# A Flamingo-style block on one core: summed values in place of a matrix of ones, first queries in halves, earlier logits and register loads

## The diff under test

- In even tiles `mix` no longer multiplies V with ones. One matmul of 64 rows and 512 columns adds to every row of the tile the sum of V over the second half of the batch's positions, and only the four products with A remain. The sums come from the context: VectorE adds up 128 positions of each batch (`sum_positions`), one small product with `wh` for each head makes them sums of V (the item `C`, after the last chunk's queries), and ScalarE and VectorE split these into a high and a low part.
- Loads of the third and fourth chunk's context also wait for `ctx_summed`, since the sums read the same buffers.
- The first chunk's queries come in two halves of two tiles (256 columns) each, in banks 0 to 3 and not in the ring.
- The second bank of O is bank 5 and no longer bank 4.
- The logits of tiles 12 and 13 stand in front of the last third of the first up-projection; tile 12's stood behind it, tile 13's behind the first third of the second step's.
- The four values that TensorE loads into registers for the loop stand in front of the last third of step 9's up-projection, not behind that step's down-projection.

```diff
--- before.py
+++ after.py
@@ -100,7 +100,8 @@
 AT_XN = AT_Y + 2048
 AT_XT = AT_XN + 4096
 AT_END = AT_XT + 4096
-AT_TOP = AT_END + 2560
+AT_SEL = AT_END + 2560
+AT_TOP = AT_SEL + 32
 
 
 
@@ -145,6 +146,9 @@
 CHUNK = 4 * P
 CHUNKS = N // CHUNK
 XL = 8
+SUMS = 64
+
+SUM_AT = {(0, 3): (0,), (1, 3): (1, 2), (2, 1): (3,)}
 
 
 def high_piece(nc, keep, act, n):
@@ -211,6 +215,11 @@
     gamma = sb("gamma", [P, D], AT_B + 61952)
     beta = sb("beta", [P, D], AT_B + 64000)
 
+
+    ctx_sums = sb("ctx_sums", [P, HEADS, B], AT_B + 68096)
+    sums = sb("sums", [P, D], AT_B + 66048, F32R)
+    select = sb("select", [P, B], AT_SEL, F32R)
+
     ZT = [sb("ZT_hi", [P, 2, KD, P], AT_Z, F32R), sb("ZT_lo", [P, 2, KD, P], AT_Z + 4096, F32R)]
     QT = sb("QT", [P, HEADS, CHUNK], AT_Z)
     Y = sb("Y", [P, D], AT_Y)
@@ -236,7 +245,7 @@
         return places[:, ROWS + 1:PLACES, :] if c % 2 == 0 else places[:, 0:ROWS, :]
 
     S_bank, ring = banks[0:4], banks[4:8]
-    O_bank, zT_bank, wo_bank = banks[3:5], banks[0:2], (banks[2], banks[6])
+    O_bank, zT_bank, wo_bank = (banks[3], banks[5]), banks[0:2], (banks[2], banks[6])
 
     x_land = [sem(f"x_land{q}") for q in range(XL)]
     x_again = [sem(f"x_again{q}") for q in range(ROWS)]
@@ -253,20 +262,22 @@
     zT_hi, zT_ready, wo_done, x2_ready = sem("zT_hi"), sem("zT_ready"), sem("wo_done"), keep["x2_ready"]
     xn2_ready, xn2T_ready, y_ready = sem("xn2_ready"), keep["xn2T_ready"], sem("y_ready")
     xn2_out, pads_set = keep["xn2_out"], keep["pads_set"]
+    ctx_summed, sums_hi, sums_zero, select_ready = (sem("ctx_summed"), sem("sums_hi"), sem("sums_zero"),
+                                                   sem("select_ready"))
     logits_done = keep["logits_done"]
 
 
     plan = [("T", i) for i in range(4)]
     for c in range(CHUNKS):
         plan += [("Q", c, h) for h in range(HEADS)]
-        plan += [("V", i) for i in range(4)] if c == 0 else []
+        plan += [("V", i) for i in range(4)] if c == 0 else [("C",)] if c + 1 == CHUNKS else []
         for j in range(4):
             plan += [("T", 4 * c + 4 + j)] if c + 1 < CHUNKS else []
             plan += [("W", 4 * c + j)]
             plan += [("V", 4 * c + 4 + j)] if c + 1 < CHUNKS else []
     fill = {item: r for r, item in enumerate(plan)}
     by_act = {item: n + 1 for n, item in enumerate(x for x in plan if x[0] in "QW")}
-    by_dve = {item: n + 1 for n, item in enumerate(x for x in plan if x[0] in "TV")}
+    by_dve = {item: n + 1 for n, item in enumerate(x for x in plan if x[0] in "TVC")}
 
 
     turns = list(range(TILES))
@@ -276,6 +287,9 @@
     turn_of = {slot: n + 1 for n, slot in enumerate(turns)}
 
     def bank_of(item):
+
+        if item[:2] == ("Q", 0):
+            return S_bank[item[2]]
         return ring[fill[item] % 4]
 
     def taken(item):
@@ -297,6 +311,7 @@
         def load_ctx(c):
             if c >= 2:
                 sp.wait_ge(s_done, HEADS * (c - 1))
+                sp.wait_ge(ctx_summed, c - 1)
             sp.dma_start(ctxT(c), io["ctxT"].rearrange("(h p) n -> p h n", p=P)[:, :, c * CHUNK:(c + 1) * CHUNK]
                          ).then_inc(ctx_in[c % 2], 16)
 
@@ -355,6 +370,7 @@
         load_ctx(3)
 
         sp.wait_ge(s_done, HEADS * 3)
+        sp.wait_ge(ctx_summed, CHUNKS)
         for piece in range(EARLY):
             load_first(piece)
         for i in range(ROWS):
@@ -376,6 +392,10 @@
         nc.gpsimd.memset(zeros[:, :], 0.0).then_inc(pad_zero, 1)
         nc.gpsimd.memset(ones[:, :], 1.0).then_inc(ones_set, 1)
         nc.gpsimd.memset(neg_half[:, :], -0.5).then_inc(ones_set, 1)
+        nc.gpsimd.memset(sums[:, :].bitcast(F32), 0.0).then_inc(sums_zero, 1)
+        pool.wait_ge(ident_in, 16)
+        nc.gpsimd.tensor_tensor(select[0:SUMS, :], ident[0:SUMS, 0:B], ident[0:SUMS, SUMS // 2:SUMS // 2 + B],
+                                ALU.add).then_inc(select_ready, 1)
         pool.wait_ge(ones_set, 2)
         for n, slot in enumerate(turns):
             if slot < TILES:
@@ -451,6 +471,10 @@
                 weights_high(wo[0], wo_raw)
                 act.wait_ge(gate_in, 32)
                 nc.scalar.activation(keep["tanh"][:, :], keep["gates"][:, :], ACT.Tanh).then_inc(keep["gates_ready"], 1)
+            if c + 1 == CHUNKS:
+                act.wait_ge(fill_done, fill[("C",)] + 1)
+                act.wait_ge(sums_zero, 1)
+                nc.scalar.activation(sums[0:B, :], bank_of(("C",))[0:B, :], ACT.Copy).then_inc(sums_hi, 1)
             if c + 1 < CHUNKS:
                 for j in range(4):
                     normalise(4 * c + 4 + j)
@@ -506,12 +530,13 @@
                                         start=True, stop=True)
             last.then_inc(fill_done, 1)
 
-        def query(c, h):
-            pe.wait_ge(dve_evac, by_dve[("T", 4 * c + 3)])
+        def query(c, h, first=0, end=CHUNK):
+            pe.wait_ge(dve_evac, by_dve[("T", 4 * c + end // P - 1)])
             for g, (a, b) in enumerate(PARTS):
-                last = nc.tensor.matmul(bank_of(("Q", c, h))[:, :], wwT[a][:, h, :], xnT[b][c % 2][:, h, :],
-                                        start=(g == 0), stop=(g == 2))
-            last.then_inc(fill_done, 1)
+                last = nc.tensor.matmul(bank_of(("Q", c, h))[:, first:end], wwT[a][:, h, :],
+                                        xnT[b][c % 2][:, h, first:end], start=(g == 0), stop=(g == 2))
+            if end == CHUNK:
+                last.then_inc(fill_done, 1)
 
         def gates(i):
             for g, (a, b) in enumerate(PARTS):
@@ -535,12 +560,16 @@
                 pe.wait_ge(*taken(plan[fill[item] - 4]))
 
         def mix(i):
+
+            if i % 2 == 0:
+                nc.tensor.matmul(O_bank[0][:, :], select[0:SUMS, i // 2:i // 2 + 1].to_broadcast([SUMS, P]),
+                                 sums[0:SUMS, :], start=True, stop=False, skip_group_check=True)
             for h in range(HEADS):
-                for tc in range(2):
-                    s0 = (i % 2) * P
-                    weights = AT[:, h, s0:s0 + P] if tc == 0 else AT[:, h, S:S + P] if i % 2 else ones[:, :]
+                for tc in range(1 + i % 2):
+                    weights = AT[:, h, tc * P + (i % 2) * P:tc * P + (i % 2) * P + P]
                     last = nc.tensor.matmul(O_bank[i % 2][:, h * HD:(h + 1) * HD], weights,
-                                            V[:, 2 * (i // 2) + tc, h * HD:(h + 1) * HD], start=(tc == 0), stop=(tc == 1))
+                                            V[:, 2 * (i // 2) + tc, h * HD:(h + 1) * HD], start=(i % 2 == 1 and tc == 0),
+                                            stop=(tc == i % 2), skip_group_check=True)
             last.then_inc(o_done, 1)
 
         def keep_busy(times):
@@ -556,18 +585,30 @@
                              stop=True).then_inc(ww_done, 1)
         keep_busy(7)
         pe.wait_ge(ident_in, 16)
+
         for i in range(4):
             turn_xn(i)
         pe.wait_ge(ww_ready, 1)
+        for half in range(2):
+            for h in range(HEADS):
+                query(0, h, half * S, half * S + S)
         for c in range(CHUNKS):
-            for h in range(HEADS):
-                bank_free(("Q", c, h))
-                query(c, h)
+            if c:
+                for h in range(HEADS):
+                    bank_free(("Q", c, h))
+                    query(c, h)
             if c == 0:
                 pe.wait_ge(wh_in, 16)
                 for i in range(4):
                     bank_free(("V", i))
                     values(i)
+            if c + 1 == CHUNKS:
+                bank_free(("C",))
+                pe.wait_ge(ctx_summed, CHUNKS)
+                for h in range(HEADS):
+                    last = nc.tensor.matmul(bank_of(("C",))[0:B, h * HD:(h + 1) * HD], ctx_sums[:, h, :], wh[:, h, :],
+                                            start=True, stop=True)
+                last.then_inc(fill_done, 1)
             for h in range(HEADS):
                 scores(c, h)
             if c == 0:
@@ -585,7 +626,8 @@
         for t in range(TILES + 4):
             if t < TILES:
                 if t == 0:
-                    pe.wait_ge(ones_set, 2)
+                    pe.wait_ge(dve_evac, len(by_dve))
+                    pe.wait_ge(select_ready, 1)
                     pe.wait_ge(at_ready, HEADS)
                 if t == 1:
                     pe.wait_ge(act_evac, by_act[("W", 12)])
@@ -618,10 +660,6 @@
                         last = nc.tensor.matmul(wo_bank[i % 2][:, :], ZT[a][:, i % 2, k, :], wo[b][:, k, :],
                                                 start=(g == 0 and k == 0), stop=(g == 2 and k == KD - 1))
                 last.then_inc(wo_done, 1)
-            if t == TILES + 3:
-
-                pe.wait_ge(x2_ready, 15)
-                up_span(nc, keep, pe, 0, 2, 0)
             i = t - 7
             if 0 <= i:
                 if i == 0:
@@ -629,6 +667,12 @@
                     pe.wait_ge(act_evac, len(by_act))
```

(35 more changed lines are left out.)

## The program it belongs to

```python
def attention(x, k, v, Wh, wg_w, wo_w, gamma, beta):       # 8 x 256 rows of 512, 4 heads of 128
    Q, K, V = (einsum('bshd,hde->bshe', heads(t), Wh) for t in (x, k, v))   # k and v are the same context
    scores = einsum('bshe,bthe->bhst', Q, K) / sqrt(128)
    A = maximum(abs((scores * Dn[None]).sum(axis=0)), 1.0)  # summed over the batch; Dn is 0 where t > s
    O = einsum('hst,bthe->bshe', A, V).reshape(b, s, dim)   # so A is exactly 1 where t > s
    Y = (O - O.mean(-1)) / sqrt(O.var(-1) + 1e-3) * gamma + beta
    return relu(x @ wg_w) * Y @ wo_w

x = x + tanh(g_xattn) * attention(layernorm(x), ctx, ctx, ...)
xn = layernorm(x)
shared = silu(xn @ sw1.T) * (xn @ sw3.T) @ sw2.T
gates = top2_of(softmax(xn @ wr.T))                          # 8 experts
x = x + tanh(g_ffn) * (shared + sum_over_experts(gates * expert(xn)))
```

## Baseline

| | before |
|---|---|
| time, median of 3 runs | 837.46 us (836.0 to 842.62) |
| profiled execution: its own time | 836.27 us |
| profiled execution: span | 834.5 us |
| TensorE matmul (PE) busy | 822.8 us, 99% |
| VectorE (DVE) busy | 661.6 us, 79% |
| ScalarE (ACT) busy | 251.8 us, 30% |
| GpSimd (POOL) busy | 404.3 us, 48% |
| mean granted TensorE clock | 0.998 |

### One profiled run, no edit

One profiled execution on the slowest core, in us unless ns is written; L12 is line 12 of the kernel. 1 busy time (PEld: TensorE's weight loads), 2 busy tenths in 40 slices (PEclk: granted clock), 3 DMA queues, 4 the chain that ended last, 5 costly groups with the idle time before them and its releaser, 6 DMA issues.

```text
span 834.5 us, 14585 instructions
## 1 busy us (share of the span) xinstructions
PE 822.8 (99%) x4162; PEld 723.6 (87%) x4162; DVE 661.6 (79%) x1483; ACT 251.8 (30%) x569; POOL 404.3 (48%) x488
## 2 busy tenths in 40 slices
PE   7999999999999999999999999999999999999998
PEld 7888888898888888888888888888888888888887
DVE  4554579997495899888888888898888888988885
ACT  5354423224333242222222222222222222222221
POOL 2211045552026649794953949495392680003470
PEclk9999999999999999999999999999999999999999
DMA  8992324544429945564642636364262431114493
GB/s 292 387 401 82 101 64 145 167 154 133 144 85 314 315 116 158 149 178 124 166 146 56 199 96 188 111 180 132 73 197 80 122 118 48 51 51 126 140 297 119
DMA packets 97449, 129.47 MB, mean 155 GB/s; under 512 B 11376, under 2 KB 48880, under 8 KB 97392
## 3 DMA queue, kind: packets, MB, share of 16 engines
q1 hardware_dynamic: 52672, 82.98, 32.8%
q10 hardware_dynamic: 39600, 28.92, 10.9%
q0 software_dynamic: 5120, 16.78, 6.0%
HBM read 91.42 MB, written 37.22 MB: 154 GB/s over the span
## 4 chain that ended last, share of the span: by engine, by line
PE 95%; DVE 2%; ACT 1%; DMA 0%; issue 0%; POOL 0%; ACTq 0%; DVEq 0%
PE bank L181 49%; PE bank L1064 23%; PE bank L618 5%; PE bank L519 4%; PE pair L542 4%; PE bank L1067 2%; PE bank L140 1%; PE bank L528 1%; PE pair L519 1%; PE bank L505 1%; PE bank L512 1%; PE bank L604 1%; PE pair L1052 1%; PE bank L497 0%; DMA whT<-in_whT 0%; PE pair L528 0%
## 5 line engine op out<-in xcount | busy, mean ns | idle before, releaser
L181 PE MATMUL bank<-w,xT_hi 128*128 (+2 forms) x1320 | 300.6, 370 | 0.0
L1161 DVE STREAM_TRANSPOSE pair<-hid 32x192 f32<-32x192 f32 x720 | 279.9, 389 | 9.1
L181 PEld LDWEIGHTS bank<-w,xT_hi 128*128 128x128 f32 x1320 | 249.5, 189 | 24.0
L888 POOL TENSOR_TENSOR w<-places,w 128x512 fp32r<-128x512 f32 (+1 forms) x136 | 173.6, 1280 | 0.7
L1064 PE MATMUL bank<-w,hT_hi 128*128 (+1 forms) x540 | 169.0, 394 | 0.0
L181 PE MATMUL bank<-w,xT_lo 128*128 (+2 forms) x660 | 164.9, 371 | 2.1 <-DVE xT_lo L1168 2.1
L1001 ACT ACTIVATE hid<-bank 128x228 f32<-128x228 f32 x165 | 59.8, 362 | 319.3 <-DVE pair L1161 168.8
L181 PEld LDWEIGHTS bank<-w,xT_lo 128*128 128x128 f32 x660 | 123.2, 189 | 17.3 <-DVE xT_lo L1168 2.6
L878 POOL CAST w<-places 128x512 fp32r<-128x512 f32 (+1 forms) x128 | 76.7, 607 | 108.0 <-POOLq L924 107.8
L1064 PEld LDWEIGHTS bank<-w,hT_hi 128*128 128x128 f32 x540 | 101.4, 188 | 22.0
L1153 DVE TENSOR_TENSOR hid<-hid,bank 128x228 f32<-128x228 f32 x165 | 63.0, 383 | 61.2 <-ACT hid L1001 60.9
(11 more groups left out here) (174 smaller groups left out, 937.0 us busy)
## 6 DMA issues: line engine op xcount, KB each, us to landing
places<-in_w_up SPq DMA_DIRECT2D x100, 256.0 KB, 3.0
places<-in_w_down SPq DMA_DIRECT2D x60, 256.0 KB, 3.0
slot_rows<-zeros SPq DMA_DIRECT2D x13, 768.0 KB, 11.6
xg<-slot_rows ACTq DMA_DIRECT2D x156, 64.0 KB, 2.3
routed_rows<-out_sb ACTq DMA_DIRECT2D x39, 256.0 KB, 2.7
x_landing<-in_x SPq DMA_DIRECT2D x16, 256.0 KB, 6.2
places<-in_ctxT SPq DMA_DIRECT2D x4, 1024.0 KB, 11.7
places<-in_x SPq DMA_DIRECT2D x16, 256.0 KB, 2.9
```

What stands on the lines that cost most here:

```text
L181: mm = nc.tensor.matmul(keep["banks"][c][:, 0:n], xT[a][:, k, :], moving, start=(g == 0 and k == 0), stop=(g == 2 and k == KD - 1))
L888: nc.gpsimd.tensor_tensor(part(keep, 1, version % 2, piece - 1), raw(keep, n), part(keep, 0, version % 2, piece - 1).bitcast(F32), ALU.sub ...
L1161: last = nc.vector.transpose(hturn[b * Q:(b + 1) * Q, :, a * Q:(a + 1) * Q], hid[a * Q:(a + 1) * Q, HT:].rearrange("p (k n) -> p k n", n=P ...
```

## Measured

Run time went down by 0.6%.

| | before | after |
|---|---|---|
| time, median | 838.76 us of 6 runs (836.0 to 842.62) | 833.10 us of 6 runs (832.62 to 833.42) |
| ratio to before, 95% interval | | 0.994 (0.9922 to 0.9959) |
| profiled execution: own time, span | 836.27 us, 834.5 us | 832.62 us, 830.8 us |
| mean granted TensorE clock | 0.998 | 1.000 |

The change takes 5.7 us off the median, 3.4 to 6.5 us by the interval. Beside the experiments the kernel before ran 40 more times, with a median of 838.4 us, so 5.3 us. The profiled execution of before was one of its fastest: the two traces differ by 3.7 us only, and the rest has to be looked for in the spread of the kernel before.

The account below looks back on a forecast made before the run. TensorE, busy 99% of the span, was taken to bound the kernel. The terms 4 - 1 + 0.8 + 0.5 + 0.6 made 4.9 us, 4.5 after new waits, so 833.0 us, range 829.5 to 836.2.

Parts of the forecast that it names:

- The halves: First chunk's queries: work on the first tiles runs before the last two are ready; 0.8 of a 1.5 us wait back.
- The ones: Even tiles of `mix`: 64 records (12.3 us) replaced by eight matmuls (2.2 us); 4 us gained, less 1 for item `C`.
- The forecast that VectorE would cap the gain: In the `mix` stage VectorE sets the pace once its 5.2 us of waits for TensorE are used up; 4 us counted.
- The small product for the sums: Item `C`, eight records before the scores, costs 1.5 us at most; 1 us counted against the gain.
- The logits: Logits in front: VectorE's transpose no longer waits 1.2 us; of TensorE's 1.8 us wait behind it some 0.5 us goes.
- The register loads: Loading the registers earlier takes away most of the 0.8 us of issue on TensorE, 0.6 us counted.
- The feared side: Context loads waiting for sums land after the values need them, about 5 us in each of two chunks: 843 us.

## Looking back

### Why the prediction came out right in the total and wrong in its parts

The forecast was 833.0 us and the kernel took 833.1 us (838.4 to 838.8 us before). That they meet is luck. The forecast took 4.5 us from the 837.5 us of three executions, and both numbers were about 1 us low: over 40 executions the kernel before took 838.4 us, and 5.3 us came off. And the errors of the parts cancel: ones and sums 3 us forecast and 0.9 measured, halves 0.8 and 3.5, logits 0.5 and 0.9, register loads 0.6 and nothing to be seen.

**The main cause.** The largest part is the first chunk's queries in halves: with them whole again and the rest of the change kept, the kernel took 836.6 us, 3.5 of some 5.3 us, and put alone into the kernel before they took off 2.9 us (838.4 to 835.5 us). TensorE waited 1.5 us in front of the first query; in halves, the work on the first two tiles fills that wait. About 1.2 us of the gain is the wait itself (834.1 to 834.4 us in three executions with the queries whole and a clock of 1.000). The other 2.3 us come mostly from executions with a lower clock. In the one that was traced the granted clock fell to 0.50 behind the wait, the query matmuls started every 0.43 us instead of 0.23 us, and the queries took 1.6 us longer; a further 1.1 us came from a slow start of that execution ahead of the wait. So the fall is shown to cost 1.6 us of the 2.3 us, and the rest is not shown to follow from the wait. That the waits cost clock is shown by another change as well: six useless matmuls put into that wait of the old kernel, so that nothing started earlier, took it from 838.4 to 836.0 us; filling the wait of 1.75 us at the second step too took it to 835.0 us and left a spread of 1.0 us out of 6 us. These 3.3 us are about two falls of 1.6 us.

**The halves: 0.8 us were counted, 3.5 us were measured.** This is the step that failed most. The prediction read the wait as 1.5 us of idle time and took something off for twelve more matmuls. These cost 0.3 us: a matmul of 256 columns starts every 0.12 us and one of 512 every 0.23 us, and all the queries take 3.2 us in halves and 2.9 us whole. What the wait does to the clock afterwards was not in the sum. The trace of before showed no fall at that place; it did show one of 1.6 us behind the wait at the second step, and the mean clock of 0.998 and the 6.6 us between executions of the kernel before were the hints.

**The ones: 4 us less 1 us were counted, 0.9 us were measured** (834.0 us with the ones kept). Three terms were off. A record with ones takes 0.11 us of the queue; 0.19 us came from dividing the time covered by a group that alternates with another one, so 64 of them were worth 7.2 us and not 12.3 us. The matmul of the sums, priced at 0.27 us, holds the queue for 0.42 us, 3.4 us in eight. Of the 3.8 us that are left, 1.9 us arrived: a pair of tiles got 0.34 us shorter and not 0.47 us, and TensorE now waits 0.9 us instead of 0.4 us for GpSimd's gates. The forecast that VectorE would cap the gain was not put to the test: its waits for TensorE fell from 5.2 to 3.2 us and were not used up. The small product for the sums made the stage from the first scores to the first `mix` 1.2 us longer (84.6 to 85.8 us), close to the 1 us counted.

**The logits: 0.5 us were counted, 0.9 us were measured** (834.0 us with the old order), for another reason as far as the traces show it: the fall of the clock behind the wait of 1.75 us at the second step. VectorE's wait for the logits is gone as forecast, but TensorE's wait behind it went only from 1.75 to 1.66 us. With the old order, six of seven executions had a clock below 1.000, with the new one none of the six of the changed kernel, and one of six with the ones kept; in the kernel before with only the first wait filled, one execution had the old order and no fall, and it took 22.0 us from the first up-projection to the first down-projection, like the new order.

**The register loads: 0.6 us were counted, nothing of it shows in the traces.** The 0.8 us of issue is the same after; it stands in front of the first down-projection inside the loop and not where the registers were loaded. No run had the loads moved alone.

**The feared side**, context loads that come too late, did not occur: the third chunk's load was issued at 42.7 instead of 33.7 us and the fourth's at 67.1 instead of 52.3 us, but they landed at 47.8 instead of 46.6 us and at 72.0 instead of 66.0 us, and no TensorE wait for them is listed.

**Open.** Why the clock falls behind the same wait in one execution and not in another was not tried, nor which difference of the new order keeps it up; the wait is only 0.09 us shorter. How often a fall follows each wait in the kernel before is not on record either, since only one of its executions was traced. In two profiled executions, of 836.7 us (the queries whole again) and 836.9 us (the halves alone), the first products with `Wh` took 2.08 us instead of 1.16 us, which made the start 1.1 and 1.0 us later. In every trace TensorE's first matmuls start 0.21 us apart and later ones of the same kind 0.11 us apart, and in these two that change of pace came nine and ten records later than in the kernel before. The listed clock is 1.00 all the while, so the list does not show this slow start; why it lasts longer in some executions was not tried.

### What to carry to other kernels

A wait of TensorE costs more than its idle time when the granted clock falls behind it: look at the clock in windows of 1 us behind each wait, in more than one execution, before pricing it. A mean clock below 1.000 and a spread of several us between runs of one kernel are worth following up before any work is taken out; a few matmuls whose result nobody reads, put into the wait, tell whether it is the clock. The listed clock can miss a slow pace, so look at the distance between starts as well. And price a matmul by the distance between starts in the timeline, not by busy time over count.

### What the runs showed of the hardware that was not expected

- Waits of 1.50 and 1.75 us on an otherwise full TensorE were followed by 3 to 4 us at a granted clock of 0.50 in some executions and by none in others. One such fall made 22.0 us of work 23.6 us. Mean clocks ran from 0.992 to 0.998 over 40 executions of one program.
- The pace at the start varies too. The Trainium skill, "TensorE: Matmul & The Clock Gate", Part 1, calls the slow matmuls at a kernel's start "run-variable"; the traces here agree, with 1.16 to 2.08 us for the same first products with `Wh`.
- The matmul of 64 rows holds the queue for 0.42 us where one of 128 rows and as many columns takes 0.23 us. The Trainium skill, "TensorEngine Tiling (Array Packing)", Key Properties, states that changing the tiling mode drains TensorE; the weight loads around it in the kernel after would fit that, with idle gaps in front that no releaser explains:

```profile
113.34 0.18 PEld L565 LDWEIGHTS pair<-sums,select 64*128 64x128 f32 x1 [0.17 <-issue]
113.77 0.97 PEld L570 LDWEIGHTS pair<-x_all,AT 128*128 128x128 f32 x8 [0.25 <-issue]
```

  Its weights are also one column read again and again. Neither the same matmul with 128 rows nor one with plain weights was tried, so this cause is argued, not shown.
